# Gates, taps and inverses of the delta stage by pairs of sequences, in a decoder of seven stages on eight cores

**Profiler page.** The page is one execution under the profiler, slowest core; times in us unless marked ns, Lnnn a source line. Parts: engine busy times, 40 slices in busy tenths (PEclk is TensorE's granted clock), DMA queues, the critical chain, the costliest instruction groups (busy, mean ns, idle before and its releaser), DMA issues. The chain is left out here.

```text
span 431.0 us, 7181 instructions; the slowest of 8 cores (426.0 to 431.0 us)
## 1 busy us (share of the span) xinstructions
PE 345.4 (80%) x2829; PEld 259.5 (60%) x2829; DVE 298.9 (69%) x668; ACT 193.6 (45%) x393; POOL 109.6 (25%) x96
## 2 busy tenths in 40 slices
PE   0869886989999999923172569995899899989995
PEld 0524764778888534401042569764678787768994
DVE  4497788684876695799999984988013636686653
ACT  0499443477762268613142212323233532449911
POOL 2017176851420119850030002220203501111000
PEclk9995897999999999985595555598599955789998
DMA  6998400000000000001000000000000000000000
GB/s 147 269 266 164 167 3 0 0 2 2 3 2 0 0 0 2 0 0 37 0 2 2 2 0 2 2 0 2 2 2 0 2 2 2 0 2 2 8 1 20
DMA packets 11117, 12.00 MB, mean 28 GB/s; under 512 B 3350, under 2 KB 8774, under 8 KB 11084
## 3 DMA queue, kind: packets, MB, share of 16 engines
q1 hardware_dynamic: 9420, 11.00, 9.7%
q10 hardware_dynamic: 1664, 0.54, 0.5%
HBM read 11.27 MB, written 0.27 MB: 27 GB/s over the span
## 5 line engine op out<-in xcount | busy, mean ns | idle before, releaser
L1073 POOL TENSOR_TENSOR delta_norm<-delta_norm,minus_half 128x8 f32<-128x8 f32 x8 | 13.3, 1665 | 108.1 <-DVE delta_norm L1125 108.1
L196 POOL TENSOR_TENSOR rstd<-spread,minus_half 128x1 f32<-128x1 f32 x24 | 13.7, 572 | 88.0 <-DVE spread L189 88.0
L858 PE MATMUL ps<-delta_wv,delta_xT 128*128 128x512 f32 x64 | 32.1, 648 | 0.2 <-ACT delta_ba L988 0.2
L1098 DVE TENSOR_TENSOR all_lanes<-ps,all_lanes 128x512 f32<-128x512 f32 x32 | 20.1, 692 | 6.5 <-POOL all_lanes L1066 4.3
L1066 POOL TENSOR_TENSOR all_lanes<-all_lanes,delta_beta 128x1024 f32<-128x1024 f32 x8 | 15.2, 1896 | 34.0 <-ACT all_lanes L1008 34.0
L1302 DVE TENSOR_TENSOR delta_x<-delta_x,delta_prod 128x30 f32<-128x30 f32 (+14 forms) x60 | 22.2, 370 | 1.9
L858 PEld LDWEIGHTS ps<-delta_wv,delta_xT 128*128 128x128 f32 x64 | 13.0, 213 | 15.1 <-issue 15.1
L1292 DVE TENSOR_TENSOR delta_prod<-delta_x 128x30 f32<-128x30 f32 (+14 forms) x60 | 19.9, 331 | 1.9
L952 PEld LDWEIGHTS ps<-all_lanes 128*128 128x128 f32 x128 | 19.9, 244 | 1.8 <-issue 0.8
L952 PE MATMUL ps<-all_lanes 128*128 128x64 f32 x128 | 20.7, 330 | 0.1
L1032 ACT ACTIVATE all_lanes<-ps 64x512 f32<-64x512 f32 x16 | 9.5, 592 | 23.8 <-PE ps L944 18.4
(11 more groups left out here) (290 smaller groups left out, 957.0 us busy)
## 6 DMA issues: line engine op xcount, KB each, us to landing
delta_wv<-in_L_attn_conv SPq DMA_DIRECT2D x4, 512.0 KB, 15.1
quant_n<-in_L_ffn_expert_w SPq DMA_DIRECT2D x1, 1024.0 KB, 8.0
early_context_wkv<-in_L_xattn_Wkv SPq DMA_DIRECT2D x1, 512.0 KB, 5.6
routed_w<-in_L_ffn_w1T SPq DMA_DIRECT2D x1, 512.0 KB, 5.1
routed_w<-in_L_ffn_w2T SPq DMA_DIRECT2D x1, 512.0 KB, 5.9
routed_w<-in_L_ffn_w3T SPq DMA_DIRECT2D x1, 512.0 KB, 6.1
early_delta_raw<-in_L_attn_WqkvT SPq DMA_DIRECT2D x2, 256.0 KB, 8.1
delta_wqk<-in_L_attn_WqkvT SPq DMA_DIRECT2D x1, 512.0 KB, 17.4
```

Source lines behind the costliest of these rows:

```text
L858: mm = nc.tensor.matmul(bank(T, b, 0), D_.xT[:, b, k:k + 128], D_.wv[:, k, 512 * h:512 * h + 512], start=(k == 0), stop=(k == 3))
L1098: mm = nc.vector.tensor_tensor(by_key_head(out[h][:, b, :, :])[:, :, r, :, :], product, by_key_head(D_.gd[h][:, b, :, :])[:, :, r, :, :], ...
```

**Timings so far.**

| what | before |
|---|---|
| median of 3 runs | 433.24 us (432.9 to 433.32) |
| the profiled execution, its own time | 432.85 us |
| its span (slowest core, core 4) | 431.0 us |
| spans of the 8 cores | 426.0 to 431.0 us, granted clock 0.835 to 0.855 |
| busy: PE, PEld, DVE | 345.4, 259.5, 298.9 us |
| busy: ACT, POOL | 193.6, 109.6 us |
| PE busy from 260 us to the end | 154.1 of 171.0 us, granted clock 0.82 |
| zeroing of the blocks' lower halves (L1317), DVE | 1.8 us |

**Reference program.**

```python
def delta_layer(hidden_states, ...):                  # NVH 16 value heads, NKH 8 key heads, DK = DV = 64
    mixed = silu(causal_conv4(hidden_states @ W_qkv.T))   # four taps per channel
    z = (hidden_states @ W_z.T).reshape(b, s, NVH, DV)
    beta = sigmoid(hidden_states @ W_b.T)
    g = -exp(A_log) * softplus(hidden_states @ W_a.T + dt_bias)
    q, k, v = split(mixed); q, k = repeat(q, 2), repeat(k, 2); q = q * DK ** (-0.5)
    def step(Sst, inp):
        q_t, k_t, v_t, g_t, b_t = inp
        Sst = Sst * exp(g_t)[..., None, None]
        kv = einsum('bhkv,bhk->bhv', Sst, k_t)
        delta = (v_t - kv) * b_t[..., None]
        Sst = Sst + k_t[..., None] * delta[..., None, :]
        return Sst, einsum('bhkv,bhk->bhv', Sst, q_t)
    o = scan(step)                                    # over the 128 positions
    h_ = o * silu(z)
    h_ = h_ * rsqrt(mean(h_ * h_) + EPS) * norm_weight
    return h_.reshape(b, s, VAL_DIM) @ W_out.T
```

**Patch.** Gates, taps and inverses are now steps of a pair (0: sequences 0 and 1, 1: sequences 2 and 3), each with its own letters (`G`, `C`, `I` for the second pair) and semaphores. An inverse holds all 16 heads of two sequences, so there are two as before. ScalarE gathers the diagonal blocks in one tile (`compact`), which one transpose over 128 partitions turns; `placed` is one transpose as well. The inverses stay as 32x32 blocks in two tiles (`turn`, `join`), ScalarE copies two bands from one to the other (`settle`), and each solve is written as two products for each head in place of one with a zero block. The steps of all engines are merged anew. The query and key tile is split by pairs, the transfers of the early weights go to other places of SBUF, the taps' transpose moves to an earlier stage, and two groups of transfers change queues.

```diff
@@ STEPS["delta"], ScalarE
-"xT ba silu_v.0 silu_z.0 decay.0 decay.1 keep_q.0 join.0 ... silu_v.1 silu_z.1 keep_q.1 join.1 ..."
+"xT ba silu_v.0 silu_z.0 decay.0 compact.0 decay.1 compact.1 settle.0 keep_q.0 join.0 ... silu_v.1 silu_z.1 settle.1 keep_q.1 join.1 ..."
@@ MERGE: new strings for all four engines; of VectorE's, around the inverses
-"...gggccggggggccgggggggggggggggcccccccc0011ccccc33c2ii2iiiiiiii...iiiccccccii...ii203023ii1iiii12iiiiiiiii0iiii2iiii2i2i0i300ii..."
+"...331ggg333gggggggggggggggggg2222222333332gcggcccc2223c222222300311c3cc3ccc3233333332302012222iii2i222iii2iiii2iiiiii1GGGiiiiii"
+"GGGGGGGGGGGGGGGGGGGGiiiiCCCCCCCiiiiiiiiiiiiiiii22iii33CCCiiCCCiiiiiiiiiiiiiiii2233IIIIIIIIII0IIIIIIIIIIIIIIIII10II00IIIIIIIIIIII..."
+CHAINS = {"g": ("gates", 0), "G": ("gates", 1), "c": ("conv", 0), "C": ("conv", 1), "i": ("inverse", 0), "I": ("inverse", 1), ...}
@@ delta_stage, tensor
+def solve(b, h, at):
+    upper, lower, rows = slice(at, at + 32), slice(at + 32, at + 64), slice(at, at + 64)
+    for i in range(8):
+        to = slice(64 * i, 64 * i + 64)
+        nc.tensor.matmul(T.ps[b][upper, to], turned(b, h)[upper, i, :], D_.v[upper, b, i, :], start=True, stop=True)
+        mm = nc.tensor.matmul(T.ps[b][lower, to], joined(b, h)[rows, i, :], D_.v[rows, b, i, :], start=True, stop=True)
@@ solve0 (solve1 alike, with rows 64:128)
-for i in range(8):
-    mm = nc.tensor.matmul(T.ps[b][0:64, 64 * i:64 * i + 64], D_.nb[0:64, 8 * b + i, :], D_.v[0:64, b, i, :], start=True, stop=True)
+solve(b, h, 0)
@@ delta_stage, scalar
-for other in range(B):                                    # silu_v.0
-    act.wait_ge(*before.done("tensor", "z_ps", other))
+for sem, value in T.early_done[b // 2]:                   # pair 0: context's out, pair 1: routed's z_ps
+    act.wait_ge(sem, value)
+def compact: for q in range(4):                           # for each half and sequence
+    rows = slice(32 * q, 32 * q + 32)
+    mm = nc.scalar.activation(D_.compact[b // 2][rows, :, heads], D_.n[h][rows, b, :, rows].rearrange("p i t -> p t i"), ACT.Copy)
+def settle: act.wait_ge(*inverse.done("vector", "placed", b // 2))
+    for rows in odd:
+        mm = nc.scalar.activation(joined(b, h)[rows, :, :], turned(b, h)[rows, :, :], ACT.Copy)
@@ gates_chain: 24 steps on [128, B, 16] become 24 for each pair on [128, 2, 16]
-makers[k]().then_inc(st.vector[0], 1)
+makers[k](*of_pair(p), D_.ba[:, 2 * p:2 * p + 2, :]).then_inc(st.vector[p], 1)
@@ conv_chain: a chunk of 128 channels for four sequences becomes two chunks for a pair
-nc.tensor.matmul(wide(k), D_.wqk[:, 128 * CHUNKS[k]:128 * CHUNKS[k] + 128], D_.xT[:, :, 3:131], start=True, stop=True)
+for c in range(2):
+    chunk = CHUNKS[k] + c
+    mm = nc.tensor.matmul(wide(p, k, c), D_.wqk[:, 128 * chunk:128 * chunk + 128], D_.xT[:, 2 * p:2 * p + 2, 3:131], start=True, stop=True)
-nc.vector.scalar_tensor_tensor(out=part(k)[:, :, late:128], in0=wide(k)[:, :, 0:128 - late], ...)
+for c in range(2):
+    mm = nc.vector.scalar_tensor_tensor(out=part(p, k, c)[:, :, late:128], in0=wide(p, k, c)[:, :, 0:128 - late], ...)
@@ inverse_chain
-for b in range(B):                                        # spread
-    dve.wait_ge(*delta.done("vector", f"n.{h}", b))
-for q in range(4):
-    mm = nc.vector.transpose(x[band(q), :, :], D_.n[h][band(q), :, :, band(q)].rearrange("p l i t -> p t l i"))
+for b in (2 * p, 2 * p + 1):
+    dve.wait_ge(*delta.done("scalar", "compact.1", b))
+nc.vector.transpose(x[:, :, :], D_.compact[p][:, :, :])
-for q in (1, 3):                                          # zeros
-    mm = nc.vector.memset(D_.nb[band(q), :, 0:32], 0.0)
-for q in range(4):                                        # placed
-    mm = nc.vector.transpose(D_.nb[band(q), :, 32 * (q % 2):32 * (q % 2) + 32].rearrange("p i t -> p t i"), x[band(q), :, :])
+nc.vector.transpose(D_.turn[p][:, :, :].rearrange("p i t -> p t i"), x[:, :, :])
@@ transfers
-SyncE: x_in0 x_in1 x_in2 x_in3 window_in quant_in0 ... bias_in routed_in ...      ScalarE: ident_in consts_in delta_small_in
+SyncE: x_in0 x_in1 x_in2 x_in3 consts_in quant_in0 ... bias_in delta_small_in routed_in ...      ScalarE: ident_in window_in
```

More of the change, by code:

```diff
@@ L65 @@
 GATES, COLUMNS = 24, range(1, 31)
-TOGETHER = {
[L67 to L72, removed]
+PAIRED = {
+    "gates": {"vector": " ".join(f"gate.{k}" for k in range(GATES)), "scalar": "exps"},
+    "conv": {"tensor": " ".join(f"project.{k}" for k in range(4)),
+             "scalar": "tap3.0 tap3.1 silu.0 silu.1 tap3.2 tap3.3 silu.2 silu.3",
+             "vector": " ".join(f"tap{t}.{k}" for k in range(4) for t in (2, 1, 0))},
+    "inverse": {"vector": "spread diagonal " + " ".join(f"product.{k} update.{k}" for k in COLUMNS) + " turned placed"},
+}
@@ L101 @@
 }
-CHAINS = {"g": ("gates",), "c": ("conv",), "i": ("inverse",), "s": ("sizes",), "w": ("quant",)}
+CHAINS = {"g": ("gates", 0), "G": ("gates", 1), "c": ("conv", 0), "C": ("conv", 1), "i": ("inverse", 0), "I": ("inverse", 1),
+          "s": ("sizes",), "w": ("quant",)}
 class Stage:
@@ L159, with __init__ @@
 class Early:
-    def __init__(self, spaces, small):
-        self.spaces, self.small, self.free = spaces, small, [LANE - EARLY] * len(spaces)
+    def __init__(self, mem, regions):
+        self.spaces, self.free = [mem.within(region, "early_") for region in regions], [size for _, size in regions]
     def __call__(self, name, shape, dt=F32):
         size = -(-int(np.prod(shape[1:])) * BYTES[dt] // 32) * 32
-        k = max(range(len(self.free)), key=lambda k: (self.free[k] >= size, -self.free[k]))
-        assert self.free[k] >= size, (name, size, self.free)
+        k = min((k for k in range(len(self.free)) if self.free[k] >= size), key=lambda k: self.free[k])
         self.free[k] -= size
@@ L578, in routed_stage @@
     gate, b1 = T.mem.keep("routed_gate", [128, E]), T.mem.keep("routed_b1", [128, E])
[L579 to L582, removed]
+    w1, w2, w3 = (T.early1(f"routed_{n}", [128, E, 128]) for n in ("w1", "w2", "w3"))
+    sw1, sw2, sw3 = (T.early1(f"routed_{n}", [128, 2, 128]) for n in ("sw1", "sw2", "sw3"))
+    parts = [T.early1(f"routed_{n}", [3, E * 128], BF16) for n in ("b2_parts", "b3_parts")]
     weights = T.mem.load("routed_in", [
@@ L942, in step @@
                 pe.wait_ge(*st.done("vector", f"sub.{h}", b))
-                for i in range(8):
-                    mm = nc.tensor.matmul(T.ps[b][64:128, 64 * i:64 * i + 64], D_.nb[64:128, 8 * b + i, :], D_.v[64:128, b, i, :], start=True, stop=True)
-                mm.then_inc(st.tensor[b], 1)
+                solve(b, h, 64)
             return step
@@ L1009, in decay, with compact, step, settle @@
             return step
+        def compact(h):
+            def step(b):
+                act.wait_ge(*st.done("vector", f"n.{h}", b))
+                heads = slice(16 * (b % 2) + 8 * h, 16 * (b % 2) + 8 * h + 8)
+                for q in range(4):
+                    rows = slice(32 * q, 32 * q + 32)
+                    mm = nc.scalar.activation(D_.compact[b // 2][rows, :, heads], D_.n[h][rows, b, :, rows].rearrange("p i t -> p t i"), ACT.Copy)
+                mm.then_inc(st.scalar[b], 1)
+            return step
+        def settle(h):
+            def step(b):
+                act.wait_ge(*inverse.done("vector", "placed", b // 2))
+                for rows in odd:
+                    mm = nc.scalar.activation(joined(b, h)[rows, :, :], turned(b, h)[rows, :, :], ACT.Copy)
+                mm.then_inc(st.scalar[b], 1)
+            return step
         def keep_q(h):
             def step(b):
+                act.wait_ge(*st.done("scalar", f"settle.{h}", b))
                 act.wait_ge(*st.done("tensor", f"first.{h}", b))
-                for rows in (slice(32, 64), slice(96, 128)):
-                    mm = nc.scalar.activation(head(D_.qh, b)[rows, :, :], T.ps[b][rows, 0:256], ACT.Copy)
+                for rows in odd:
+                    mm = nc.scalar.activation(turned(b, h)[rows, :, :], T.ps[b][rows, 0:256].rearrange("p (i n) -> p i n", n=32), ACT.Copy)
                 mm.then_inc(st.scalar[b], 1)
@@ L1055, in step @@
             def step(b):
-                pool.wait_ge(*gates.done("vector", f"gate.{GATES - 1}"))
+                if h:
+                    for sem, value in T.early_done[b // 2]:
+                        pool.wait_ge(sem, value)
+                pool.wait_ge(*gates.done("vector", f"gate.{GATES - 1}", b // 2))
                 for k in range(2):
@@ L1169, in vector @@
[L1169 to L1179 removed]
+            lambda a, beta, e, u, z, w, p, ba: one(beta, ba[:, :, 0:16], -87.0, None, ALU.max),
@@ new lines, in vector @@
+            lambda a, beta, e, u, z, w, p, ba: nc.vector.tensor_tensor(a, ba[:, :, 16:32], over(D_.dt_bias), ALU.add),
+            lambda a, beta, e, u, z, w, p, ba: two(e, a, -1.0, a, ALU.mult, ALU.max),
+            lambda a, beta, e, u, z, w, p, ba: one(u, e, 2.0, None, ALU.add),
+            lambda a, beta, e, u, z, w, p, ba: nc.vector.reciprocal(u, u),
```

(85 more changed lines are left out.)

245 lines of the change are left out of this document (108 added, 137 removed), and 4 rows, old and new, of the table STEPS.

**Estimate beforehand.** VectorE was taken to bound 180 to 260 us, TensorE the rest. From 433 us: 30 less for idle TensorE, 8 less for the clock, 20 more for the solves, giving 415 us, range 402 to 430.

**Effect.** The kernel now needs 16.4% more time.

| what | before | after |
|---|---|---|
| median | 433.07 us (432.26 to 433.32, 4 runs) | 504.14 us (502.95 to 505.13, 4 runs) |
| ratio, 95% interval | | 1.1644 (1.1612 to 1.1675) |
| the profiled execution, time and span | 432.85, 431.0 us | 502.95, 501.4 us (core 7) |
| spans of the 8 cores | 426.0 to 431.0 us | 492.3 to 501.4 us |
| busy: PE, PEld, DVE | 345.4, 259.5, 298.9 us | 426.4, 299.2, 293.8 us |

The account below looks back on a forecast made before the run.

Parts of the forecast that it names:

- the term for the solves: On TensorE's path: each of 16 solves has 8 more products, at 0.7 to 2 us per solve, 20 us together.
- The strongest way to the other side: Short dependent products at the low clock to the end; pairing's gain lost, products cost 32 us, time near 438 us.
- Idle TensorE: 30 of 42 us to go, 8 more by the clock: Between 180 and 260 us, pairing takes away 30 of 42 us idle TensorE; continuous large matmuls hold the clock up, 8 us.
- The second half of the idea: The second pair's inverse can run under the first pair's solves; part of the 30 us of idle TensorE.
- The first half: The first pair's inverse can run while TensorE works on the other pair's routed stage; part of the 30 us.
- VectorE: 15 us less: Between 180 and 260 us: transposes and zeroing 24 us less, smaller gates and taps 8 to 9 us back.
- ScalarE's new copies: ScalarE gets 32 gathering and 16 settling copies at 0.38 us each, 18 us, mostly in its idle time.

**Why the prediction was wrong.**

**The main cause: the solves.** The change splits each product of a solve into a 32x32 and a 64x32 one and lets them alternate. With only that split put into the old kernel it took 501.4 us (one run), 68 us more than the 433.2 us beside it; with it taken out of the changed kernel (one 64x64 product for each head, on other weights) it took 433.3 us, 71 us less. It is the whole loss of 71 us.

**The step that failed** is the term for the solves: eight more products in each of 16, at 0.7 to 2 us a solve, 20 us together. It took a product's price from a row in which all products use one tile of the array, and had no price for the change between two tile sizes. Measured, a solve went from 1.14 to 3.6 us at the high clock and from 1.97 to 5.5 us at the low one, 2.5 to 3.5 us more in each. The number was not the matter: with as many products of a single tile size, 64x32, the old kernel took 438.7 us (one run), only 5.5 us more, as the two ran side by side. Three orders of the same work are thus priced at the low clock: one size, alternating halves, 1.9 us a solve; two sizes in two groups of eight, 3.7 us (the changed kernel took 469.7 us so); two sizes alternating, 5.5 us. "TensorEngine Tiling (Array Packing)" in the Trainium skill, section Key Properties, names both behaviours, the drain at a change of tiling mode and the parallel work of tiles; the traces agree with both, with starts 0.34 us apart where the size changes and 0.01 us apart within a pair of one size.

At one and the same clock these prices add 16 x 2.5 = 40 to 16 x 3.5 = 56 us. The traces show more: the solves kept TensorE busy for 85.8 us in the changed kernel and for 25.1 us with one product per head, 61 us of the 69 by which these two profiled executions differ. The clock makes up the difference inside the solves: 14 of the 16 ran at the low level, where with one product per head 10 did. TensorE's other work took 6 us more and its idle time was 2 us longer. From 260 us to the end the mean granted clock was 0.70, against 0.83 with one product per head. That the split lowered the clock fits the old kernel too (0.783 to 0.791 on its cores with the split, 0.835 to 0.855 without), but no run held the clock fixed, so its share in microseconds is argued, not shown.

**The strongest way to the other side** was that the gain of the pairing would be lost and the solve's products, at the low clock, would cost 32 us, for 438 us in all. It had both signs right. Its price for the products was about half of the 61 us that they took, and the gain was lost ahead of the first solves, not behind them as it had said (see below).

**Idle TensorE: 30 of 42 us to go, 8 more by the clock.** This failed too, and the other error hid it. With the solves' split removed the rest of the change made 433.3 us, the time of before (0.998 of it). TensorE was then still idle 33 of the 80 us between 180 and 260 us, and its granted clock there was 0.64 to 0.70 on the eight cores, against 0.62 to 0.66 before. The second half of the idea held: from the turning of the first inverse to the end it took 187 to 190 us, about 20 us less than before. The first half did not: on its slowest core the first inverse, begun at 185.4 us as before, was turned at 242.3 us in place of 222.3, 20 us later. The forecast had no term for this. Of these 20 us, 11.4 were steps of the inverse held beside GpSimd's work, as a run with that work all but left out shows. The other 8.6 go with the second pair's gates, taps and key products, which stand in VectorE's order before the inverse's end; no run moved them, so that part is read from the trace alone.

**VectorE: 15 us less.** The removed work was sized well, even low: the transposes fell by 24.4 us and the zeroing's 1.8 us went; the taps rose by 3.2 us. The forecast put all of it, and both inverses, between 180 and 260 us, but the second inverse before was turned only at 288.5 us. VectorE's busy time fell by 5 us only, because more of its steps were held while GpSimd worked. The inverses' products and updates took 52.7 us in place of 42.1, as GpSimd's rows and beta products of the second pair now fall under the first pair's inverse. In the start-up three small steps took 4.1, 5.0 and 4.6 us, where the kernel before had one such step, of 4.8 us. With GpSimd's work of the second pair all but left out the kernel took 419.3 us in place of 433.3; with eight preparatory steps moved behind GpSimd's first two long products, 422.7 us. So a good part of the missing gain was a collision that no term of the sum had. The page "SBUF — State Buffer" of the Trainium skill, section "Who interferes with whom", says that a VectorE instruction with two SBUF inputs contends with a GpSimd one that reads SBUF, and that a cast can. The durations agree: 4.10 us beside a GpSimd product of 4.04 us, and 5.01 us for a cast beside one of 5.03 us.

**ScalarE's new copies** were forecast at 0.38 us each, from a copy out of PSUM. The 32 gathering ones took 0.64 us, 20.6 us together, and the 16 settling ones 0.41 us, 6.6 us together: 27 us in place of 18. They were also said to lie mostly in ScalarE's idle time, off the path. They do not: in the changed kernel 12.2 us of the gathering copies stand in the chain of work that ended last, and 14.8 us with one product per head. The first inverse waits for them, and later other copies stand behind them in ScalarE's order. No run took them out.

**What to carry to other kernels.**

Before a product is split to save a zero block or a transpose, look at the tile size in its row: products of one size that write different rows of the output overlap, and products of two sizes in turn cost about three times as much, so pad to one size (438.7 us here, against 501.4), group by size, or leave the product whole (433.2 us). After work has been moved against other engines' work, set VectorE's small steps with SBUF inputs beside GpSimd's in time: a step that lasts as long as GpSimd's is a wait that the profile books as busy. And when a change bundles several things, take out the one with the new instruction form first; here it hid that all the rest together was worth nothing. Before work is moved to an engine with idle time, see what waits for it and what stands behind it.

**What the runs showed of the hardware.**

- Two 64x32 products that write different rows of the output start within 0.01 us of each other, a pair every 0.10 us at the low clock; a 32x32 and a 64x32 one in turn (four instructions) take 0.69 us at the low clock and 0.45 at the high one, where four of one tile size in a row take 0.46 us at the low one (1.84 us for 16).
- A cast of 16x128 elements with a single SBUF input was held for 5.01 us under a GpSimd product of 5.03 us. Copies and products that read PSUM ran at their usual length beside GpSimd's long products (0.68 us for a copy of 128x512 under a GpSimd product of 5.08 us, and outside one).
- A transpose of 32x32 blocks over 128x1024 elements took 1.25 us where both sides are contiguous, and 1.9 to 2.1 us where one is strided; over 32 partitions and strided it took 1.9 us as well, so that the count of partitions made next to no difference.
